# Cross attention in a decoder layer: values as the stationary operand for two heads, probabilities scaled by GpSimd

**Profiler page.** How to read it: one execution, slowest core, us unless ns; L and a number is a source line. 1 busy time by engine, 2 the same in 40 slices (tenths; PEclk the granted TensorE clock), 3 DMA queues, 4 the chain that set the end, 5 groups by cost and what they waited for, 6 DMA issues and landing times. The chain is left out here.

```text
span 1366.9 us, 25049 instructions
## 1 busy us (share of the span) xinstructions
PE 1235.4 (90%) x8314; PEld 1094.1 (80%) x8314; DVE 919.3 (67%) x2895; ACT 667.5 (49%) x1471; POOL 307.2 (22%) x345
## 2 busy tenths in 40 slices
PE   5879998989999899889998989999896489999997
PEld 4669988957899797679988957899796468888886
DVE  6767767767576787567767766576776875555554
ACT  4636626663565475536627652565474322333232
POOL 2201005140000431300005140000430183333332
PEclk9999999999999999999999999999998589999999
DMA  6025400010551001025400010651701002222221
GB/s 254 1 64 134 112 17 1 1 63 1 128 137 46 17 1 63 1 63 135 113 17 1 2 62 1 140 132 40 292 1 35 9 15 40 40 39 34 38 39 24
DMA packets 45658, 80.35 MB, mean 59 GB/s; under 512 B 8448, under 2 KB 18176, under 8 KB 45024
## 3 DMA queue, kind: packets, MB, share of 16 engines
q1 hardware_dynamic: 37376, 69.19, 18.7%
q0 software_dynamic: 6720, 9.18, 4.1%
q10 hardware_dynamic: 1440, 0.39, 0.1%
HBM read 28.01 MB, written 8.78 MB: 27 GB/s over the span
## 5 line engine op out<-in xcount | busy, mean ns | idle before, releaser
L1051 ACT ACTIVATE b_pp<-b_pp,b_nm 128x256 f32<-128x256 f32 x256 | 116.0, 501 | 70.8 <-DVE b_nm L1089 69.9
L927 PEld LDWEIGHTS bank<-b_va,b_pt 128*128 128x128 f32 x1024 | 130.0, 194 | 4.6
L927 PE MATMUL bank<-b_va,b_pt 128*128 128x65 f32 x1024 | 130.5, 272 | 0.0
L1386 PE MATMUL bank<-c_v,c_pt 128*128 128x68 f32 x768 | 102.2, 269 | 4.2 <-DVE c_pt L1622 3.7
L1386 PEld LDWEIGHTS bank<-c_v,c_pt 128*128 128x128 f32 x768 | 97.2, 191 | 8.0 <-DVE c_pt L1622 7.2
L100 PE MATMUL bank<-e_up_low,e_xh 128*128 x210 | 90.6, 432 | 7.6 <-DVE e_xl L208 6.1
L1089 DVE CUSTOM_DVE_ANT_0 b_pp<-bank,mask 128x256 f32<-128x256 f32 x256 | 97.0, 418 | 0.0
L1924 ACT ACTIVATE e_th<-bank 128x512 f32<-128x512 f32 x35 | 21.0, 601 | 153.8 <-PE bank L102 153.8
L1810 POOL DMA_INDIRECT out<-e_ys,e_ids x35 | 56.4, 1612 | 146.4 <-DVE e_ys L2053 146.3
L1364 PE MATMUL bank<-c_kv,c_qv 128*128 128x128 f32 (+1 forms) x512 | 89.2, 298 | 0.0
L1289 POOL TENSOR_SCALAR c_qv<-c_rot,const 128x512 fp32r<-128x512 f32 x48 | 74.3, 1566 | 64.4 <-ACT c_rot L1502 64.4
(11 more groups left out here) (404 smaller groups left out, 3647.1 us busy)
## 6 DMA issues: line engine op xcount, KB each, us to landing
b_kst<-b_kh SPq DMA_DIRECT2D x128, 128.0 KB, 2.3
k_low_twice<-b_kl SPq DMA_DIRECT2D x128, 128.0 KB, 2.4
b_qst<-b_ql SPq DMA_DIRECT2D x64, 128.0 KB, 2.3
raw_up<-in_w SPq DMA_DIRECT2D x4, 768.0 KB, 10.1
raw_down<-in_w SPq DMA_DIRECT2D x4, 768.0 KB, 12.0
XN<-in_x SPq DMA_DIRECT2D x5, 512.0 KB, 3.3
context<-in_ctxT SPq DMA_DIRECT2D x4, 512.0 KB, 5.3
mask<-in_mask SPq DMA_DIRECT2D x4, 512.0 KB, 5.9
```

The costliest lines, as they stand in the source:

```text
L927: ins = pe.matmul(O2[u % 2][:, at:at + VW], pt[:, n % 2, kt * S + qt * P:kt * S + (qt + 1) * P], va[:, b * QT + kt, 2 * j + hp, :], start= ...
L1051: act.activation(pp[:, n % 3, qt, :], pp[:, n % 3, qt, :], ACT.Exp, bias=nm[:, n % 4, qt:qt + 1], scale=-1.0).then_inc(s["probs_exp"], 1)
L1386: ins = pe.matmul(OB[u % 2][:, at:at + AKV * AVW], pt[:, n % 4, i * P:(i + 1) * P], v[:, b * QT + kt].rearrange("p a b -> p (a b)"), start ...
```

**Timings so far.**

| | before |
|---|---|
| time, median of 3 runs (lowest to highest) | 1363.24 us (1362.51 to 1365.64) |
| the profiled execution's own time (span) | 1366.9 us |
| PE matmul busy | 1235.4 us, 90% |
| PE weight load busy | 1094.1 us, 80% |
| VectorE (DVE) busy | 919.3 us, 67% |
| ScalarE (ACT) busy | 667.5 us, 49% |
| GpSimd (POOL) busy | 307.2 us, 22% |

**Reference program.**

```python
qh, kh, vh = proj_heads(q, Wq), proj_heads(k, Wk), proj_heads(v, Wv)
scores = jnp.einsum('bhqd,bhkd->bhqk', qh, kh) + attn_mask
probs = jax.nn.softmax(scores, axis=-1)
ctx = jnp.einsum('bhqk,bhkd->bhqd', probs, vh)
ctx = ctx.transpose(0, 2, 1, 3).reshape(b, s, -1)
return jnp.einsum('bse,de->bsd', ctx, Wo)
```

**Modification.** The values become the stationary operand: two heads' values, 64 columns each, are matmul'd into the upper and lower 64 partitions of one PSUM bank, with 256 columns of turned probabilities moving, so that the result is already transposed and no heads are turned back. The column of ones goes; ScalarE's exponential also gives the row sums, VectorE inverts them, and GpSimd scales each head's probabilities before they are turned. Scores run three heads ahead, with four buffers for probabilities. A pair's values are issued at the next even n, ahead of that turning. The output projection goes by pairs of heads, most of it inside the loop's last third. The low parts of the keys have one buffer in place of two.

```diff
-        va = sb("va", [P, GT, XH, VW])
-        pp = sb("pp", [P, 3, QT, S])
+        va = sb("va", [P, GT, XH, XD])
+        AHEAD, PB = 3, 4
+        pp = sb("pp", [P, PB, QT, S])
...
         def next_projection(n):
-            if n % 4 == 1 and n // 4 + 2 < ET:
+            if n % 4 == 0 and n // 4 + 2 < ET:
                 return n // 4 + 2, 0
-            if n % 4 == 3 and n // 4 + 3 < ET:
+            if n % 4 == 2 and n // 4 + 3 < ET:
                 return n // 4 + 3, 1
...
         def _(pool):
+            def normalise(n):
+                pool.wait_ge(s["sums_inverted"], n + 1)
+                pool.tensor_tensor(pp[:, n % PB], pp[:, n % PB], rc[:, n % PB].unsqueeze(2).to_broadcast([P, QT, S]),
+                                   ALU.mult).then_inc(s["probs_normalised"], 1)
...
             def turn(n):
-                pe.wait_ge(s["probs_exp"], 2 * (n + 1))
+                pe.wait_ge(s["probs_normalised"], n + 1)
...
-            def values(n):
-                u, hp = n // 2, n % 2
+            def values(u):
                 j, b = u // 2, u % 2
-                pe.wait_ge(PT[n % 2], n // 2 + 1)
-                if hp == 0 and u >= 2:
-                    pe.wait_ge(s["heads_normalised"], u - 1)
-                for qt in range(QT):
-                    for kt in range(QT):
-                        at = (hp * QT + qt) * VW
-                        ins = pe.matmul(O2[u % 2][:, at:at + VW], pt[:, n % 2, kt * S + qt * P:kt * S + (qt + 1) * P],
-                                        va[:, b * QT + kt, 2 * j + hp, :], start=kt == 0, stop=kt == QT - 1)
+                for hp in range(2):
+                    pe.wait_ge(PT[hp], u + 1)
+                if u >= 2:
+                    pe.wait_ge(s["heads_low"], u - 1)
+                for kt in range(QT):
+                    for hp, rows in enumerate(own_rows):
+                        ins = pe.matmul(O2[u % 2][rows, 0:S], va[:, b * QT + kt, 2 * j + hp, :],
+                                        pt[:, hp, kt * S:(kt + 1) * S], start=kt == 0, stop=kt == QT - 1)
                 ins.then_inc(s["values_ready"], 1)
...
-            scores(0)
-            scores(1)
+            for n in range(AHEAD):
+                scores(n)
             for n in range(NHD + 1):
-                if n + 2 < NHD:
-                    scores(n + 2)
+                if n + AHEAD < NHD:
+                    scores(n + AHEAD)
+                if n == NHD:
+                    project_out(1, 4)
+                    project_out(1, 5)
+                if n >= 2 and n % 2 == 0:
+                    values(n // 2 - 1)
                 if n < NHD:
                     turn(n)
                 if next_projection(n):
                     project(*next_projection(n))
-                if n >= 1:
-                    values(n - 1)
...
+                if 23 <= n < 30:
+                    project_out(0, n - 23)
+                if NHD - 2 <= n < NHD:
+                    project_out(1, 2 * (n - NHD + 2))
+                    project_out(1, 2 * (n - NHD + 2) + 1)
+            project_out(1, 6)
+            project_out(0, 7)
+            project_out(1, 7)
...
-            for n in range(NHD):
-                for qt in range(QT):
-                    act.wait_ge(s["scores_masked"], 2 * n + qt + 1)
-                    act.activation(pp[:, n % 3, qt, :], pp[:, n % 3, qt, :], ACT.Exp, bias=nm[:, n % 4, qt:qt + 1],
-                                   scale=-1.0).then_inc(s["probs_exp"], 1)
...
+            for n in range(NHD + AHEAD + 1):
+                if n >= AHEAD and n - AHEAD < NHD and (n - AHEAD) % 2 == 0:
+                    place_probs(n - AHEAD)
+                if n < NHD:
+                    for qt in range(QT):
+                        act.wait_ge(s["scores_masked"], 2 * n + qt + 1)
+                        act.activation(pp[:, n % PB, qt, :], pp[:, n % PB, qt, :], ACT.Exp, bias=nm[:, n % PB, qt:qt + 1],
+                                       scale=-1.0, accum_out=sums[:, n % PB, qt:qt + 1]).then_inc(s["probs_exp"], 1)
+                if n == 1:
+                    place(2, 1)
+                elif n >= AHEAD and next_projection(n - AHEAD):
+                    place(*next_projection(n - AHEAD))
...
+                if n >= 5 and n % 2:
+                    high((n - 5) // 2)
...
-            for n in range(NHD + 3):
+            for n in range(NHD + AHEAD + 2):
                 if n < NHD:
                     masked(n)
-                if n >= 1 and next_projection(n - 2):
-                    place_low(*next_projection(n - 2))
-                if 1 <= n <= NHD and (n - 1) % 2:
-                    place(n - 1)
-                if n >= 3 and n % 2:
-                    normalise((n - 3) // 2)
...
+                if 1 <= n <= NHD:
+                    invert(n - 1)
+                if n == 2:
+                    place_low(2, 1)
+                elif n > AHEAD and next_projection(n - AHEAD - 1):
+                    place_low(*next_projection(n - AHEAD - 1))
+                if n >= AHEAD and n - AHEAD < NHD and (n - AHEAD) % 2:
+                    place(n - AHEAD)
+                if n >= 6 and n % 2 == 0:
+                    low((n - 6) // 2)
```

More of the change, by code:

```diff
@@ L33 @@
 ET = XI // P
-VW = XD + 1
 AH, AKV, AD = 16, 4, 16
@@ L785, in stage_cross @@
         qst, kst = sb("qst", [P, 2, 2, GN], FR), sb("kst", [P, 2, 2, GN], FR)
-        ql, kh, kl = sb("ql", [P, GN], FR), sb("kh", [P, GN], FR), sb("kl", [P, 2, GN], FR)
+        ql, kh, kl = sb("ql", [P, GN], FR), sb("kh", [P, GN], FR), sb("kl", [P, GN], FR)
         klst = KL
-        va = sb("va", [P, GT, XH, VW])
-        pp = sb("pp", [P, 3, QT, S])
-        nm = sb("nm", [P, 4, QT])
+        va = sb("va", [P, GT, XH, XD])
+        AHEAD, PB = 3, 4
+        pp = sb("pp", [P, PB, QT, S])
+        nm, sums, rc = sb("nm", [P, PB, QT]), sb("sums", [P, PB, QT]), sb("rc", [P, PB, QT])
         pt = sb("pt", [P, 2, 2 * S])
-        rc = sb("rc", [P, 2, QT, 2])
-        ot = sb("ot", [P, GT, XI])
+        first_heads = sb("first_heads", [P, 2, ET // 2, GN], FR)
         PJ, S3, T2, O2 = ps[0], ps[1:4], ps[4:6], ps[6:8]
@@ L799, in stage_cross @@
         NV = GT * 2
-        EARLY = (NHD - 6, NHD - 4, NHD - 2, NHD)
-        TB = (PJ, PJ, PJ, PJ, T2[0], T2[1], PJ, T2[0])
-        RB = (*S3, O2[0])
+        RB = [bank[:, i * D:(i + 1) * D] for bank in (PJ, S3[2]) for i in range(QT)]
         SIZE = {n: W[n][0].shape[1] * W[n][0].shape[2] for n in LATE}
@@ L807, in stage_cross, with heads @@
         block = own.enter_context(nc.Block())
-        def heads(part, t):
-            x = ((eh, el)[part][:, t * 4 * P:(t + 1) * 4 * P] if t < 2 else K[("uh", "ul")[part]][:, t - 2, :])
-            return x.rearrange("p (k n) -> p k n", k=4)
+        def heads(part, j):
+            if j < ET // 2:
+                return first_heads[:, part, j, :]
+            if j < ET // 2 + KD:
+                return (eh, el)[part][:, (j - ET // 2) * GN:(j - ET // 2 + 1) * GN]
+            return K[("uh", "ul")[part]][:, j - ET // 2 - KD, :]
         def bank_of(j, which):
@@ L853, in _ @@
                         sp.dma_start(klst[j % 2][rows, hp, :].bitcast(F32),
-                                     kl[own_rows[hp], j % 2, :].bitcast(F32)).then_inc(ML[j % 2], 16)
+                                     kl[own_rows[hp], :].bitcast(F32)).then_inc(ML[j % 2], 16)
                 sp.wait_ge(s["q_low"], j + 1)
@@ L861, in _ @@
         def _(pool):
[L862 to L866, removed]
+            def normalise(n):
+                pool.wait_ge(s["sums_inverted"], n + 1)
+                pool.tensor_tensor(pp[:, n % PB], pp[:, n % PB], rc[:, n % PB].unsqueeze(2).to_broadcast([P, QT, S]),
+                                   ALU.mult).then_inc(s["probs_normalised"], 1)
+            for n in range(NHD):
+                normalise(n)
+                if n % 4 == 3 and n // 4 < len(SPLIT):
+                    i = n // 4
+                    name, k = SPLIT[i]
+                    pool.wait_ge(w["cross_high"], i + 1)
+                    pool.tensor_tensor(piece_of(W[name][1], name, k, SIZE[name]), piece_of(RAWS[name], name, k, SIZE[name]),
+                                       piece_of(W[name][0], name, k, SIZE[name]).bitcast(F32),
+                                       ALU.subtract).then_inc(w["cross_low"], 1)
         @block.tensor
@@ L914, in turn @@
                         ins = pe.transpose(T2[n % 2][:, kt * S + qt * P:kt * S + (qt + 1) * P],
-                                           pp[:, n % 3, qt, kt * P:(kt + 1) * P], ident)
+                                           pp[:, n % PB, qt, kt * P:(kt + 1) * P], ident)
                 ins.then_inc(s["probs_turned"], 1)
-            def values(n):
-                u, hp = n // 2, n % 2
+            def values(u):
                 j, b = u // 2, u % 2
-                pe.wait_ge(PT[n % 2], n // 2 + 1)
-                if hp == 0 and u >= 2:
-                    pe.wait_ge(s["heads_normalised"], u - 1)
```

(94 more changed lines are left out.)

**Outcome.** New time over old: 1.0578, so slower.

| | before | after |
|---|---|---|
| time, median | 1362.88 us (1360.41 to 1365.64) | 1442.26 us (1440.26 to 1443.67) |
| ratio | | 1.0578, 95% interval 1.0559 to 1.0597 |
| the profiled execution's own span | 1366.9 us | 1439.8 us |
| mean granted TensorE clock | 0.961 | 0.937 |

A forecast was written before the change was run, and what follows sets the result against it. The prediction took a ring of waits through the engines' queues over each pair to bound the loop: 12 us added, about 6 given back, net 6 us a group, 25 over four, so 1388 us, 8 in 10 between 1345 and 1435.

The forecast's parts named there:

- Direction and mechanism: Whole kernel: slower, chance 0.68, because the order of the queues makes each pair in the loop wait.
- this ring: Loop, from one even turning through ScalarE, VectorE and values to the next: 6.7 us with queries, 5.4 with keys.
- GpSimd's scaling off the path: In the loop, GpSimd's scaling, about 1.4 us a head, has three heads of lead and delays nothing.
- The values: TensorE's values of a pair: about 0.9 us if both heads run together, held likelier, or 1.75 us one after another.
- The end of the group: Last five pairs and tail: about 6 us given back by shorter values, the transposes and the hidden projection.
- six and five such pairs a group add 12 us: Loop pairs with a projection: six at 6.7 us (queries), five at 5.4 (keys), against 5.0 each, add 12 us.
- the alternative: In the loop, shorter handing over and queues already ahead: ring takes 5 us, kernel 1340 us; chance of faster 0.27.

**Why the prediction was wrong on the size.**

The prediction gave 1388 us, 8 in 10 between 1345 and 1435; the changed kernel took 1442.26.

The main cause of the slowdown is an order on VectorE. A pair is an even and an odd head, and to turn a head is to transpose its probabilities on TensorE. In each step of the changed loop that has both, VectorE forms the low part of the last projection (what is left of a result when its high part is taken off) before it copies the odd head's turned probabilities to SBUF; a pair's values wait for that copy, and the next even turning stands behind the values on TensorE. In the kernel before, the projection followed the odd turning instead of the even one, and the odd head's copy came a step ahead of the low part. With only these two statements of VectorE exchanged, the kernel took 1374.67 us in place of 1442.26: 67.6 of the 79 us. With a buffer of its own for the third pair's low keys besides, it took 1365.31 us, level with the kernel before (1.0010, 0.9992 to 1.0028).

- **Direction and mechanism: right.** The prediction named this ring (even turning, ScalarE's copy, exponentials and copy of the projection, VectorE's low part, copy of the odd head, values) and gave 6.7 us for a pair with queries. With TensorE's idle time filled by matmuls whose result nobody reads, so that the clock stayed full, such a pair took 6.66 us.
- **GpSimd's scaling off the path: right.** With the scaling left out, the kernel took 1442.44 us in place of 1442.26. A scaling took 1.04 us; 1.4 had been taken.
- **The values: right.** A pair's eight passes took 1.02 us at the full clock (0.9 was taken for both heads side by side, 1.75 one after another; 1.63 before).
- **The end of the group: right.** From the turning of the twelfth pair to the last output projection, the first group took 32.8 us before and 26.8 after: 6 us given back, as predicted from the shorter values, the transposes that go and the output projection inside the loop.
- **The step that failed** is the size of one term, "six and five such pairs a group add 12 us" (6.7 us with queries and 5.4 with keys, against 5.0 each): from the first turning to that of the twelfth pair the first group took 57.9 us before and 77.9 after, so they added 20. Four things were mis-sized. First, the lower clock was left out: TensorE stands for 1.3 us in a pair with keys and 2.2 us with queries, the granted clock was 0.93 in the mean of a 40 us window of such pairs, and work on the ring behind the idle time runs in part at the lower level, 1.2 in place of 2.4 GHz (values 1.9 us instead of 1.0). With the idle time filled the kernel took 18.1 us less, and these eleven pairs 4.5 us less (73.4). Second, the first pair took 11.3 us instead of 6.7, behind a wait of 2.85 us for the single buffer of the low keys, which the prediction had not followed, and at the lower clock for 6.8 us. Third, a pair with keys has a longer branch of the ring than the one that was summed to 5.4 us: VectorE first masks the next scores, and TensorE makes these only behind the projection; undisturbed such a pair takes 5.77 us, 1.8 us more over five pairs. Against this, the kernel before took 57.9 us for the eleven pairs and not 55, since its first pair took 7.8. Together: 12 + 4.5 + 4.6 + 1.8 - 2.9 = 20.
- **Left out besides:** the first turning comes 1.5 us later (17.06 against 15.57 us from the start of the stage, with the sums inverted and scaled first), and TensorE stands 4.3 instead of 2.1 us between the last output projection and the next stage. For the first group 20 + 1.5 + 2.2 - 6 makes 17.7 us; from the start of one cross attention to that of the next it took 19.6 us more, so 1.9 us lie outside the stage and were not followed. The groups took 16.8 to 19.6 us more in the traces; 6 had been forecast. (The two profiled executions lie 72.9 us apart, the medians 79.4.)
- **Where the alternative failed:** the way to a faster kernel that the prediction named, 1340 us, held that the queues would be ahead when the projections arrive. In this ring no queue got ahead: VectorE stood idle for 2.6 us ahead of the masking in the very pair in which TensorE then stood 2.2 us for its copy.

Moving the values behind the turning and the projection, the obvious remedy, gave 1439.4 us. There each projection waits for the low part of the one before it in their common PSUM bank, with the values and the even head's copy between them: 6.6 us from one to the next in the mean of a group.

What was argued and not isolated: the split of the 12 us that VectorE's order alone leaves over the kernel before. The buffer took 9.4 of them; the start and the end of the stage were read from the traces only. The sum reads that ScalarE's exponentials now bring (0.19 us each) were not left out in any run.

**What to carry to other kernels.**

When an instruction is moved ahead in one engine's queue, follow each wait it brings through the order of the other queues until it either leaves the loop or comes back to the same engine; if it comes back, a turn of the loop takes no less than the sum of that ring, whatever the engines' busy times say. Price each branch that joins at an in-order engine, not only the one first seen, and add the clock that TensorE loses while it stands. Look first for two independent statements of one queue that can change places: here that was worth 68 us, and moving the blocked work itself 3.

**What the runs showed of the hardware.**

Two matmuls with 64 stationary columns each, into the upper and the lower 64 partitions of a bank, ran as if at one price. In the timeline of the changed kernel, at the lower clock, the weight loads come by twos, 0.42 us apart (140.06 and 140.48); in the trace's records the passes of two heads start 0.04 us apart, and the next two 0.43 us later at the lower clock and 0.22 at the full one. At the full clock eight passes of 256 columns took 1.02 us, 0.13 us each, though a transpose pass of 128 columns alone takes 0.11. The Trainium skill, page "TensorE: Matmul & The Clock Gate", section "Why this matters for your kernels", states for small-M matmuls (few stationary columns) that outputs at different partition slices land in distinct column groups, and gives 2.38x for three tiles of 32 columns. The trace here agrees in kind: by the transposes' price the eight passes would take 1.75 us, 1.7 times what they took.

The lower clock was paid for on the chain: with eight matmuls a pair whose result nobody reads, placed where TensorE stood, the granted clock of the 40 us window was 1.00 in place of 0.93 and the kernel took 18 us of 1442 less.
